# A six-layer decoder block on one core: one weight-preparation block, expert rows scattered to token order, row moments by VectorE's aggregation

## The chip, the cores and the metric

The kernel runs on one core of a Trainium2 chip. The metric is the device time of one execution in microseconds (us). TensorE (PE in the rows) multiplies matrices, VectorE (DVE), ScalarE (ACT) and GpSimd (POOL) work on tiles, SyncE (SP) issues most DMAs; each runs its own instruction list, and semaphores order them.

## The reference

`x` is 8 sequences of 256 tokens of 512 values, float32. Six layers follow one another, each closed by a layer norm over the 512 values of a row:

```python
x = _layernorm(x + _L0_attn_ref(x, ...))      # state-space layer, 32 heads of 64
x = _layernorm(x + _L0_xattn_ref(x, ctx, ctx))   # softmax over ctx products
x = _layernorm(x + _L0_ffn_ref(x, ...))       # fp8-quantised x, one 512x512 product
x = _layernorm(x + _L1_attn_ref(x, ...))      # differential attention, 16 heads
x = _layernorm(x + _L1_xattn_ref(8, 256, 512, decay, first, x, ctx))  # time recurrence
x = _layernorm(x + _L1_ffn_ref(x, ...))       # 8 experts, two per token
...
# _L0_attn_ref, first and last steps
zxbca = x @ W_in.T                             # W_in: 8224 x 512
y = (y - mu) * rsqrt(var + EPS) * gamma + beta # over 2048 values
return y @ W_out.T                             # W_out: 512 x 2048
...
# _L1_ffn_ref: top-2 of 8 experts, shares sum to 1
out = sum_s share_s * down_e(silu(gate_e(x)) * up_e(x))
```

## The kernel before

The layers run one after the other; each is a block of five instruction lists and works through the sequences b = 0 to 7 (two row tiles of 128 tokens each, `NT` = 2).

**Preparation.** Matrix products run in bf16 on a high and a low part of each float32 operand (`hi`, `lo`), so W_out and W_in are turned once at the start: TensorE transposes 128x128 pieces, four to a PSUM bank; ScalarE casts the bank to `hi`; VectorE subtracts to get `lo`. `prepare_out_projection` loads the four row blocks of W_out whole, and VectorE first weighs each of them with beta (L250, for the row sum that becomes `bw`) and with gamma (L253, in place, for the row sum that becomes `neg_gw`), 2048 columns at a time; only then are its 16 tiles turned. `prepare_in_projection` is a second block after it: 65 tiles, loaded in groups of four into two row buffers (`in_rows`, L286 and L290), each group reloaded once its tiles are turned. SP's first load of the second block is issued after the first block has ended.

**Layer norm.** `layernorm_moments` (called through `close_moments` or directly in `ssm_layer`) runs on VectorE: a bn_stats for each of the two row tiles (L51), then seven instructions of 128x2 elements (L53 to L59) that combine the statistics of even and odd columns to mean and variance. Each instruction waits for the one before it by a semaphore (`Steps`). One more (L103, L709) adds epsilon; GpSimd raises to -0.5; VectorE or ScalarE applies mean and root.

**Experts.** `time_layer` routes: GpSimd sends each token's number to its expert's place in `token_table` by indirect DMAs. `experts_layer` (tiles with `mo_`) reads 39 blocks of 128 token numbers, and for each block GpSimd gathers the rows of x (L2416), TensorE transposes them and does gate, up and down, ScalarE copies the result to `y` (two buffers), and SP stores it as block j of `expert_rows` (L2194). `find_goals` on VectorE works out where each token's two rows lie. When all blocks are stored, the combining part runs over the sequences: for each, GpSimd gathers the two rows of every token (`y0`, `y1`, four indirect DMAs of 128 rows), ScalarE weighs y0 (L2302), GpSimd adds it to x (L2445), VectorE adds y1 with its share (L2382) and takes the moments, GpSimd takes the root (L2439), ScalarE normalises (L2307), SP stores. x has three buffers here: sequence b + 3 is loaded when the store of sequence b has landed.

Of the kernel before, what the change touches and what calls it, by code (L numbers as in the profile page):

```python
# [145 lines left out]
def prepare_out_projection(k, ctx):  # L146
# [5 lines left out]
    k.d_col = sb("d_col", [P, PAIRS])  # L152
    with ExitStack() as local:
        tmp = lambda name, shape, dt=F32: local.enter_context(nc.sbuf_tensor(name, shape, dt))
        sem = lambda name: local.enter_context(nc.semaphore(name))
# [4 lines left out]
        rows_in, small_in, d_in, d_turned = [sem(f"out_rows_in{o}") for o in range(KT)], sem("small_in"), sem("d_in"), sem("d_turned")  # L160
        pool_step, ident_ready, const_ready = sem("pool_step"), sem("ident_ready"), sem("const_ready")
        beta_sum, weighted, turned, hi_done, lo_done, fold_done, fold_kept = (
            sem(x) for x in ("beta_sum", "weighted", "turned", "hi_done", "lo_done", "fold_done", "fold_kept"))
        block = local.enter_context(nc.Block())

        @block.sync
        def _(sp):
            sp.dma_start(d_rows[:], a["L0_attn_D"].rearrange("(j q) p -> j (q p)", q=2)).then_inc(d_in, 16)
            sp.dma_start(beta_bc[:], a["L0_attn_beta"].partition_broadcast(P)).then_inc(small_in, 16)
            sp.dma_start(gamma_bc[:], a["L0_attn_gamma"].partition_broadcast(P)).then_inc(small_in, 16)  # L170
            for o in range(KT):
                sp.dma_start(rows[:, o, :], a["L0_attn_W_out"][o * P:(o + 1) * P, :]).then_inc(rows_in[o], 16)

        @block.gpsimd
        def _(pool):
# [5 lines left out]
            pool.memset(k.zeros_b[:], 0.0).then_inc(pool_step, 1)  # L181
            pool.wait_ge(pool_step, 6)
# [14 lines left out]
        def _(pe):  # L197
            pe.wait_ge(ident_ready, 1)

            pe.wait_ge(d_in, 16)  # L200
            pe.transpose(bank[7][:, 0:PAIRS], d_rows[:], k.ident[0:PAIRS, 0:PAIRS]).then_inc(d_turned, 1)
            for o in range(KT):
                pe.wait_ge(weighted, o + 1)
                for q in range(4):
                    n = 4 * o + q
                    if n == 7:
                        pe.wait_ge(fold_kept, 1)
                    if n >= 8:
                        pe.wait_ge(lo_done, n - 7)
# [25 lines left out]
        def _(dve):  # L235
# [2270 lines left out]
```

## Time and profile before

| | us |
|---|---|
| median of three runs | 2716.6 (lowest 2714.3) |
| the profiled execution: its time | 2720.56 |
| its span, first to last instruction | 2718.8 |
| both preparation blocks | 0 to 120 |
| state-space layer | 120 to 1263 |
| context, its weights, quantised layer | 1263 to 1566 |
| attention | 1566 to 2083 |
| time recurrence | 2083 to 2434 |
| experts: plan and 39 blocks, then combining | 2434 to 2632.7, 2632.7 to 2718.8 |

Busy shares of the span: TensorE 75%, VectorE 67%, ScalarE 43%, GpSimd 34%; mean granted TensorE clock 0.853 of full speed. One execution was profiled; lines named L... are those of the kernel before. A row of the timeline gives start, duration, engine, line, operation, output and inputs, and in brackets how long the engine had been idle and what ended that.

### The profile page before, as it was taken

To read this page: it belongs to the slowest core of one execution; us is meant where nothing else is said; L and a number is where in the kernel's file an instruction comes from. 1 tells how busy PE (TensorE), PEld (TensorE's weight loads), DVE (VectorE), ACT (ScalarE), POOL (GpSimd) and SP (SyncE) were. 2 spreads that over 40 slices of the span, in tenths; PEclk is the share of its full clock that TensorE was granted. 3 is DMA by queue.
4 is the path that set the end of the run, shared out by engine and by line. 5 is a ranking of instruction groups with operands and counts; after the bars stand their busy time and mean duration, and the time that the engine had idled before them with its cause. 6 is when DMAs were issued, how large, how long until landed. Compare 5 with 4: busy or idle time off the path is not lost. (4 is left out here: it accounts for less than half of the span.)

```text
span 2718.8 us, 53177 instructions
## 1 busy us (share of the span) xinstructions
PE 2038.4 (75%) x17898; PEld 1455.6 (54%) x17898; DVE 1811.0 (67%) x3678; ACT 1181.1 (43%) x2804; POOL 929.9 (34%) x816
## 2 busy tenths in 40 slices
PE   4699999999999999995763589989984212209970
PEld 4578777878787878783321255556542112105530
DVE  5556757575757575754787847777875999954434
ACT  2444443444444444342334246666662544413432
POOL 0034444444444444443211201112112466542226
PEclk7799999999999999997885689899986555559985
DMA  4500000000000000003222210010002153223335
GB/s 182 182 1 1 24 0 23 0 23 0 23 0 23 0 23 0 17 0 127 103 90 84 102 38 9 24 40 31 16 16 79 62 77 68 72 66 105 117 112 189
DMA packets 76370, 146.51 MB, mean 54 GB/s; under 512 B 7512, under 2 KB 17025, under 8 KB 75489
## 3 DMA queue, kind: packets, MB, share of 16 engines
q1 hardware_dynamic: 69520, 126.46, 14.2%
q0 software_dynamic: 6736, 18.66, 2.3%
q8 instruction: 58, 0.95, 0.1%
q14 instruction: 56, 0.45, 0.1%
HBM read 109.60 MB, written 35.49 MB: 53 GB/s over the span
## 5 line engine op out<-in xcount | busy, mean ns | idle before, releaser
L733 POOL TENSOR_TENSOR ys_lo<-y,ys_hi 128x256 bf16<-128x256 f32 x128 | 86.1, 673 | 596.4 <-ACT ys_hi L599 596.4
L131 PE MATMUL bc_ps<-xt_hi,win_hi 128*128 128x256 bf16 x1024 | 279.8, 273 | 0.0
L131 PE MATMUL bc_ps<-xt_lo,win_hi 128*128 128x256 bf16 x1024 | 279.7, 273 | 0.0
L131 PE MATMUL bc_ps<-xt_hi,win_lo 128*128 128x256 bf16 x1024 | 279.6, 273 | 0.0
L728 POOL TENSOR_TENSOR mixs_lo<-mix,mixs_hi 128x768 bf16<-128x768 f32 x128 | 212.3, 1658 | 137.6 <-ACT mixs_hi L594 137.6
L591 ACT ACTIVATE decay<-decay 128x768 f32<-128x768 f32 x128 | 108.3, 846 | 287.2 <-DVE decay L633 287.2
L620 DVE TENSOR_TENSOR xv_lo<-xz_ps,xv_hi 128x256 bf16<-128x256 f32 x128 | 54.2, 423 | 210.7 <-ACT th L589 210.7
L131 PE MATMUL xz_ps<-win_hi,xt_hi 128*128 (+1 forms) x1024 | 178.1, 219 | 0.0
L131 PE MATMUL xz_ps<-win_lo,xt_hi 128*128 (+1 forms) x1024 | 178.1, 219 | 0.0
L131 PE MATMUL xz_ps<-win_hi,xt_lo 128*128 (+1 forms) x1024 | 178.1, 219 | 0.0
L633 DVE SCALAR_TENSOR_TENSOR decay<-e_ps,run_col,far 128x256 f32<-128x256 f32 (+1 forms) x512 | 177.5, 409 | 0.3
L617 DVE TENSOR_TENSOR bc_lo<-bc_ps,bc_hi 128x512 bf16<-128x512 f32 x128 | 88.3, 690 | 126.4 <-ACT bc_hi L586 123.1
L1576 DVE TENSOR_REDUCE at_neg_top<-at_s_ps 128x2 f32<-128x512 f32 (+1 forms) x192 | 123.4, 684 | 64.2 <-PE at_s_ps L1422 60.8
L588 ACT CAST xv_hi<-xz_ps 128x256 bf16<-128x256 f32 x128 | 47.7, 372 | 269.6 <-PE xz_ps L131 269.6
L131 PE MATMUL xz_ps<-xt_hi,win_hi 128*128 128x256 bf16 x512 | 139.6, 273 | 1.8 <-DVE st L678 1.8
L131 PE MATMUL xz_ps<-xt_lo,win_hi 128*128 128x256 bf16 x512 | 139.6, 273 | 0.0
L131 PE MATMUL xz_ps<-xt_hi,win_lo 128*128 128x256 bf16 x512 | 139.6, 273 | 0.0
L641 DVE TENSOR_TENSOR mix<-g_ps,decay 128x768 f32<-128x768 f32 x128 | 122.5, 957 | 22.3 <-ACT decay L591 21.3
L1686 POOL TENSOR_TENSOR at_rms<-at_ms,neg_half 128x16 f32<-128x16 f32 x16 | 48.9, 3058 | 236.1 <-DVE at_ms L1612 236.1
L594 ACT CAST mixs_hi<-mix 128x768 bf16<-128x768 f32 x128 | 106.5, 832 | 51.6 <-DVE mix L641 50.6
L1418 PE MATMUL at_s_ps<-at_keys,at_q 32*128 32x512 f32 (+1 forms) x512 | 120.8, 571 | 1.2 <-ACT at_prob_first L1512 1.2
L1512 ACT ACTIVATE at_prob_last<-at_s_ps,at_neg_top 128x256 f32<-128x256 f32 x256 | 118.5, 486 | 1.2 <-DVE at_neg_top L1576 0.4
(478 smaller groups left out, 6664.3 us busy)
## 6 DMA issues: line engine op xcount, KB each, us to landing
in_rows<-in_L_attn_W_in_dram SPq DMA_DIRECT2D x16, 1024.0 KB, 5.3
expert_rows<-mo_y SPq DMA_DIRECT2D x39, 256.0 KB, 2.0
out_rows<-in_L_attn_W_out_dram SPq DMA_DIRECT2D x4, 1024.0 KB, 11.8
x_sb<-in_x_dram SPq DMA_DIRECT2D x8, 512.0 KB, 4.3
res<-in_x_dram SPq DMA_DIRECT2D x8, 512.0 KB, 3.8
x_scratch<-res SPq DMA_DIRECT2D x8, 512.0 KB, 2.8
cx_x<-x_scratch SPq DMA_DIRECT2D x8, 512.0 KB, 5.6
cx_c<-in_ctx_dram SPq DMA_DIRECT2D x8, 512.0 KB, 6.5
```

The source lines that it names most:

```text
L131: last = pe.matmul(out, lhs[i], rhs[j], start=start and n == 0, stop=stop and n == len(PARTS) - 1, skip_group_check=not check)
L591: act.activation(decay[:], decay[:], ACT.Exp, scale=-1.0).then_inc(decay_done, 1)
L594: act.copy(mixs[0][:], mix[:]).then_inc(mix_hi, 1)
L617: dve.tensor_tensor(bc[1][:], flat(bc_ps[:]), bc[0][:], ALU.subtract).then_inc(bc_lo, 1)
L620: dve.tensor_tensor(xv[par][1][:], flat(xz_ps[:, 0:L]), xv[par][0][:], ALU.subtract).then_inc(xv_lo, 1)
L633: last = dve.scalar_tensor_tensor(decay[:, h, lo:hi], e_ps[:, h * L + i * P:(h + 1) * L], r_s, k.far[:, 0:hi - lo], ALU.subtract, ALU.max)
L641: dve.tensor_tensor(mix[:], g_v[:, :, 0:EW], decay[:], ALU.mult).then_inc(mix_done, 1)
L728: pool.tensor_tensor(mixs[1][:], mix[:], mixs[0][:], ALU.subtract).then_inc(mix_lo, 1)
L733: pool.tensor_tensor(ys[1][:], y[:], ys[0][:], ALU.subtract).then_inc(y_lo, 1)
L1418: pe.matmul(ps[:, g * width:(g + 1) * width], q[par][rs, m, i * P:(i + 1) * P], keys[par][rs, m, :, 0:(i + 1) * P], start=(g == 0), stop=F ...
L1512: last = act.activation(prob[i][p % 4][:, h, r, :], ps[:, c0:c0 + w], ACT.Exp, bias=neg_top[p % 4][:, col], accum_out=total[r][par][:, p, ...
L1576: dve.tensor_reduce(neg_top[p % 4][:, 4 * i + 2 * h:4 * i + 2 * h + len(parts)], ps[:].rearrange("p (g c) -> p g c", c=w), AX.X, ALU.max, ...
```

## The change

Three parts.

**One preparation block.** `prepare_projections` replaces both blocks. W_out is now loaded in four column groups of 512 and W_in in 16 groups of 512 rows, all through four row buffers `pr_rows`; 16 tiles of W_out and 65 of W_in pass through a ring of six banks. Gamma is a column after the turn, so ScalarE's copy and VectorE's subtraction apply it as a per-partition scale; its row sum is taken by TensorE from the split weights (`sum_weighted`, 32 products with a matrix of ones, interleaved with tiles 16 to 31). The beta sums stay on VectorE, as 16 instructions of 512 columns. The loops are written out.

**Moments by bn_aggr.** In all six layers the two bn_stats are issued without a wait between them; after one wait come a one-column memset, one bn_aggr for each row tile, and one wait.

**Scatter.** The table's entries now hold slot times 2048 plus token (empty places hold 4096 or more), so the block's numbers say where each result row belongs. GpSimd scatters each finished block of `y` into `expert_rows` in token order by one indirect DMA (empty places go to spare rows of their own), four steps behind its gathers. The combining part then reads y0 and y1 by plain loads from SP; GpSimd issues none. x has eight buffers, all loaded at the layer's start. Clearing the table takes two DMAs for one.

```diff
-MOMENT_STEPS = NT + 7
+MOMENT_STEPS = NT + 1
 def layernorm_moments(dve, step, rows, bn, mv):
     for i in range(NT):
-        step(dve.bn_stats(bn[:, i, :], rows[:, i, :]))
-    even, odd = bn[:, :, 1], bn[:, :, 4]
-    step(dve.tensor_tensor(mv[:, 2, :], even, odd, ALU.subtract))
-    step(dve.tensor_tensor(mv[:, 3, :], mv[:, 2, :], mv[:, 2, :], ALU.mult))
-    step(dve.tensor_tensor(mv[:, 2, :], bn[:, :, 2], bn[:, :, 5], ALU.add))
-    step(dve.scalar_tensor_tensor(mv[:, 1, :], mv[:, 3, :], DM / 4, mv[:, 2, :], ALU.mult, ALU.add))
-    step(dve.tensor_scalar(mv[:, 1, :], mv[:, 1, :], 1.0 / DM, None, ALU.mult))
-    step(dve.tensor_tensor(mv[:, 0, :], even, odd, ALU.add))
-    step(dve.tensor_scalar(mv[:, 0, :], mv[:, 0, :], 0.5, None, ALU.mult))
+        dve.bn_stats(bn[:, i, :], rows[:, i, :]).then_inc(step.sem, 1)
+    step.n += NT
+    dve.wait_ge(step.sem, step.before + step.n)
+    dve.memset(mv[:, 2, 0:1], 0.0)
+    for i in range(NT):
+        last = dve.bn_aggr(mv[:, 0:2, i], bn[:, i, :])
+    step(last)
...
+def prepare_projections(k, ctx):
...
+    SLOTS, RING = 4, 6
+    OUT_GROUPS, IN_GROUPS = PAIRS // 4, A0 // (4 * P)
+    GROUPS, OUT_TILES = OUT_GROUPS + IN_GROUPS, PAIRS
+    TILES_ALL = 4 * GROUPS + 1
...
+        w_in_v = w_in[0:A0, :].rearrange("(g i p) d -> p g i d", p=P, i=4)
+        w_out_v = a["L0_attn_W_out"].rearrange("(o p) (g c) -> p g o c", p=P, g=OUT_GROUPS)
...
+            def load_beta(g):
+                if g > 1:
+                    sp.wait_ge(beta_sum, KT * (g - 1))
+                sp.dma_start(beta_bc[g % 2][:], a["L0_attn_beta"][g * DM:(g + 1) * DM].partition_broadcast(P)).then_inc(beta_in[g % 2], 16)
+            for g in range(GROUPS):
+                if g >= SLOTS:
+                    sp.wait_ge(turned, 4 * (g - SLOTS + 1))
+                    if g - SLOTS < OUT_GROUPS:
+                        sp.wait_ge(beta_sum, KT * (g - SLOTS + 1))
+                sp.dma_start(rows[g % SLOTS][:], w_out_v[:, g] if g < OUT_GROUPS else w_in_v[:, g - OUT_GROUPS]).then_inc(rows_in[g % SLOTS], 16)
+                if g < 2:
+                    load_beta(g)
+                elif g == OUT_GROUPS - 1:
+                    load_beta(2)
+                    load_beta(3)
+            sp.dma_start(rate_rows[:], w_in[A0:PROJ, :]).then_inc(rate_in, 16)
...
+            def turn(n):
+                g, i = divmod(n, 4)
+                if n >= RING:
+                    pe.wait_ge(lo_done, n - RING + 1)
+                if g == GROUPS:
+                    pe.wait_ge(rate_in, 16)
+                elif i == 0:
+                    pe.wait_ge(rows_in[g % SLOTS], 16 * (g // SLOTS + 1))
+                ps, src = ring[n % RING], rows[g % SLOTS]
+                for t in range(KT):
+                    if g == GROUPS:
+                        last = pe.transpose(ps[:, t * H:(t + 1) * H], rate_rows[:, t * P:(t + 1) * P], k.ident[0:H, 0:H])
+                    elif g < OUT_GROUPS:
+                        last = pe.transpose(ps[:, t * P:(t + 1) * P], src[:, t, i * P:(i + 1) * P], k.ident[:])
+                    else:
+                        last = pe.transpose(ps[:, t * P:(t + 1) * P], src[:, i, t * P:(t + 1) * P], k.ident[:])
+                last.then_inc(turned, 1)
+            def sum_weighted(j):
+                pe.wait_ge(lo_done, j + 1)
+                for w in range(2):
+                    last = pe.matmul(gw_ps[:], ones_b[:], k.wout[w][:, j, :], start=(j + w == 0), stop=(j == PAIRS - 1 and w == 1))
+                return last
+            pe.wait_ge(ones_ready, 1)
+            for n in range(TILES_ALL):
+                turn(n)
+                if OUT_TILES <= n < OUT_TILES + PAIRS:
+                    last = sum_weighted(n - OUT_TILES)
+            last.then_inc(gw_done, 1)
...
+            act.wait_ge(cols_kept, 2)
+            for n in range(TILES_ALL):
+                (hi, _), ps, scale = tile_parts(n)
                 act.wait_ge(turned, n + 1)
-                act.copy(hi, ps).then_inc(hi_done, 1)
+                if scale is None:
+                    act.copy(hi, ps).then_inc(hi_done, 1)
+                else:
+                    act.activation(hi, ps, ACT.Copy, scale=scale).then_inc(hi_done, 1)
...
+            def weigh_beta(g):
+                dve.wait_ge(rows_in[g % SLOTS], 16)
+                dve.wait_ge(beta_in[g % 2], 16 * (g // 2 + 1))
+                for o in range(KT):
+                    dve.scalar_tensor_tensor(k.win[1][:, KT - 1, A0 - DM:A0], rows[g % SLOTS][:, o, :], 1.0, beta_bc[g % 2][:], ALU.mult, ALU.mult,
+                                             accum_out=b_part[:, o, g:g + 1]).then_inc(beta_sum, 1)
+                    dve.wait_ge(beta_sum, KT * g + o + 1)
+            for n in range(TILES_ALL):
+                (hi, lo), ps, scale = tile_parts(n)
+                if n % 4 == 0 and n < OUT_TILES:
+                    weigh_beta(n // 4)
+                dve.wait_ge(hi_done, n + 1)
...
+                    dve.scalar_tensor_tensor(lo, ps, scale, hi, ALU.mult, ALU.subtract).then_inc(lo_done, 1)
...
+                if n == OUT_TILES:
+                    dve.tensor_reduce(b_col[:], b_part[:], AX.X, ALU.add).then_inc(beta_total, 1)
+            dve.wait_ge(gw_done, 1)
+            dve.tensor_scalar(k.neg_gw[:], gw_ps[:], -1.0, None, ALU.mult).then_inc(fold_kept, 1)
+            dve.wait_ge(bw_done, 1)
+            dve.tensor_copy(k.bw[:], col_ps[:]).then_inc(fold_kept, 1)
...
+            step(pool.iota(token[:], [[ROOM, 2], [P, TILES]], base=0, channel_multiplier=1))
+            step(pool.iota(no_token[:], [[1, P]], base=2 * ROOM, channel_multiplier=0))
...
         def _(sp):
-            def load(b):
+            for b in range(B):
+                sp.dma_start(x[b][:], rows(x_in, b)).then_inc(x_loaded[b], 16)
+            for i in range(2):
+                sp.wait_ge(y_stored[i], 16 * ((BLOCKS - i + 1) // 2))
+            def fetch(b):
                 if b > 2:
-                    sp.wait_ge(stored[b % 3], 16 * (b // 3))
-                sp.dma_start(x[b % 3][:], rows(x_in, b)).then_inc(x_loaded[b % 3], 16)
-            for b in range(3):
-                load(b)
-            for j in range(BLOCKS):
-                sp.wait_ge(y_kept, j + 1)
-                sp.dma_start(ys[j * P:(j + 1) * P, :], y[j % 2][:]).then_inc(y_stored[j % 2], 16)
+                    sp.wait_ge(first_added, b - 2)
+                sp.dma_start(y0[b % 3][:], rows(ys, b)).then_inc(y0_in[b % 3], 16)
+                if b > 2:
+                    sp.wait_ge(summed, b - 2)
+                sp.dma_start(y1[b % 3][:], rows(ys, B + b)).then_inc(y1_in[b % 3], 16)
+            def store(b):
+                sp.wait_ge(ln_done, NT * (b + 1))
+                sp.dma_start(rows(x_out, b), x[b][:]).then_inc(stored, 16)
             for b in range(B):
-                sp.wait_ge(ln_done, NT * (b + 1))
-                sp.dma_start(rows(x_out, b), x[b % 3][:]).then_inc(stored[b % 3], 16)
-                if b + 3 < B:
-                    load(b + 3)
-            for i in range(3):
-                sp.wait_ge(stored[i], 16 * ((B - i + 2) // 3))
+                fetch(b)
+                if b > 3:
+                    store(b - 4)
+            for b in range(B - 4, B):
+                store(b)
+            sp.wait_ge(stored, 16 * B)
...
+            step(dve.tensor_copy(code[:], xt_ps[1][:, 0:BLOCKS]))
+            step(dve.tensor_scalar(token[:], code[:], float(ROOM), -float(ROOM), ALU.is_ge, ALU.mult))
+            step(dve.tensor_tensor(token[:], token[:], code[:], ALU.add))
+            dve.tensor_scalar(rows_i[:], token[:], ROOM - 1.0, None, ALU.min).then_inc(rows_known, 1)
+            step(dve.scalar_tensor_tensor(spare[:], code[:], 2.0 * ROOM, jspare[:], ALU.is_ge, ALU.mult))
+            dve.tensor_tensor(goal_i[:], code[:], spare[:], ALU.add).then_inc(goal_known, 1)
...
             pool.wait_ge(rows_known, 1)
-            for j in range(BLOCKS):
-                if j > 1:
-                    pool.wait_ge(turned, j - 1)
-                gather(xg[j % 2][:], x_in, rows_i[:, j:j + 1], gathered[j % 2])
-            pool.wait_ge(goal_known, 1)
-            for i in range(2):
-                pool.wait_ge(y_stored[i], 16 * ((BLOCKS - i + 1) // 2))
-            def fetch(b):
-                if b > 2:
-                    pool.wait_ge(first_added, b - 2)
-                for i in range(NT):
-                    gather(y0[b % 3][:, i, :], ys, goal_i[:, 0, NT * b + i:NT * b + i + 1], y0_in[b % 3])
-                if b > 2:
-                    pool.wait_ge(summed, b - 2)
-                for i in range(NT):
-                    gather(y1[b % 3][:, i, :], ys, goal_i[:, 1, NT * b + i:NT * b + i + 1], y1_in[b % 3])
+            def scatter(j):
+                pool.wait_ge(y_kept, j + 1)
+                pool.indirect_dma_start(ys, bass.IndirectOffsetOnAxis(ap=goal_i[:, j:j + 1], axis=0), y[j % 2][:], None).then_inc(y_stored[j % 2], 16)
+            AHEAD = 4
+            for j in range(BLOCKS + AHEAD):
+                if j < BLOCKS:
+                    if j > 1:
+                        pool.wait_ge(turned, j - 1)
+                    gather(xg[j % 2][:], x_in, rows_i[:, j:j + 1], gathered[j % 2])
+                if j == 1:
+                    pool.wait_ge(goal_known, 1)
+                if j >= AHEAD:
+                    scatter(j - AHEAD)
```

On VectorE at the start of the program, the first preparation block before (out_rows is W_out, fold_col the row sums):

```order
L244 COPY d_col<-out_bank 128x16
L250 SCALAR_TENSOR_TENSOR unused,fold_col<-out_rows,beta_bc 128x2048
L253 SCALAR_TENSOR_TENSOR out_rows,fold_col<-out_rows,gamma_bc 128x2048
L250 SCALAR_TENSOR_TENSOR unused,fold_col<-out_rows,beta_bc 128x2048
L253 SCALAR_TENSOR_TENSOR out_rows,fold_col<-out_rows,gamma_bc 128x2048
L241 TENSOR_TENSOR wout_lo<-out_bank,wout_hi 128x4x128 x4
```

The same place now, up to the end of the one block:

```order
L289 COPY d_col<-pr_col 128x16
L289 COPY g_col<-pr_col 128x16
L297 SCALAR_TENSOR_TENSOR win_lo,b_part<-pr_rows,beta_bc 128x512 x4
L308 SCALAR_TENSOR_TENSOR wout_lo<-pr_bank,g_col,wout_hi 128x512 x4
...
L306 TENSOR_TENSOR win_lo<-pr_bank,win_hi 128x4x128 x63
L306 TENSOR_TENSOR win_lo<-pr_bank,win_hi 128x4x32
L312 TENSOR_SCALAR neg_gw<-pr_gw 128x512
L314 COPY bw<-pr_col 128x512
```

The pass with gamma is gone, the beta pass is cut into pieces of 512, and the tiles of W_in follow those of W_out directly.

On GpSimd in the experts' layer before (mo_xg are gathered rows of x, mo_y_0 to mo_y_2 the gathered results), from the blocks into the combining part:

```order
L2416 DMA mo_xg<-x_scratch,mo_rows_i 128x512 x39
L2416 DMA mo_y_0<-expert_rows,mo_goal_i 128x512 x4
L2416 DMA mo_y_1<-expert_rows,mo_goal_i 128x512 x4
L2445 TENSOR_TENSOR mo_x<-mo_x,mo_y_0 128x1024
L2416 DMA mo_y_2<-expert_rows,mo_goal_i 128x512 x4
L2445 TENSOR_TENSOR mo_x<-mo_x,mo_y_1 128x1024
L2439 TENSOR_TENSOR mo_rstd<-mo_var,neg_half 128x2
```

The same place now, the last blocks and the first sequences:

```order
L2399 DMA mo_xg<-x_scratch,mo_rows_i 128x512
L2405 DMA expert_rows<-mo_y,mo_goal_i 9088x512
L2399 DMA mo_xg<-x_scratch,mo_rows_i 128x512
L2405 DMA expert_rows<-mo_y,mo_goal_i 9088x512 x5
L2425 TENSOR_TENSOR mo_x<-mo_x,mo_y_0 128x1024
L2425 TENSOR_TENSOR mo_x<-mo_x,mo_y_1 128x1024
L2421 TENSOR_TENSOR mo_rstd<-mo_var,neg_half 128x2
```

A scatter stands behind each gather from the fifth on, and no gather is left between the adds.

On VectorE, the moments of one sequence in the combining part, before:

```order
L51 BN_STATS mo_bn<-mo_x 128x6 x2
L53 TENSOR_TENSOR mo_mv<-mo_bn 128x2
L54 TENSOR_TENSOR mo_mv<-mo_mv 128x2
L55 TENSOR_TENSOR mo_mv<-mo_bn 128x2
L56 SCALAR_TENSOR_TENSOR mo_mv<-mo_mv 128x2
L57 TENSOR_SCALAR mo_mv<-mo_mv 128x2
L58 TENSOR_TENSOR mo_mv<-mo_bn 128x2
L59 TENSOR_SCALAR mo_mv<-mo_mv 128x2
L103 TENSOR_SCALAR mo_var<-mo_mv 128x2
```

And now:

```order
L51 BN_STATS mo_bn<-mo_x 128x6 x2
L54 MEMSET mo_mv 128x1
L56 BN_AGGR mo_mv<-mo_bn 128x2 x2
L101 TENSOR_SCALAR mo_var<-mo_mv 128x2
```

Seven small instructions have become three, and the same holds in the other five layers.

## Rows read from the trace of the kernel before

**Rows 1.** Windows: length; busy PE, PEld, DVE, ACT, POOL; clock, DMA share, GB/s.
```profile
0.00:120.00 120.00, 63.59 (x341) 58.76 (x341) 71.77 (x100) 46.35 (x82) 2.84 (x16) 0.76 0.52 193
120.00:1263.00 1143.00, 1104.67 (x12528) 892.99 (x12528) 730.81 (x1649) 469.43 (x920) 497.42 (x536) 0.99 0.03 11
1346.43:1365.11 18.68, 14.07 (x65) 6.69 (x64) 16.02 (x32) 8.29 (x15) 4.90 (x3) 0.91 0.32 113
1511.54:1524.23 12.69, 7.16 (x24) 2.89 (x24) 11.36 (x18) 4.01 (x5) 3.05 (x2) 0.63 0.36 135
1566.00:2083.00 517.00, 451.01 (x2944) 274.11 (x2944) 363.32 (x808) 313.83 (x1248) 73.06 (x32) 0.89 0.07 24
2250.30:2290.59 40.29, 8.65 (x61) 7.34 (x61) 37.91 (x51) 18.51 (x27) 25.23 (x11) 0.50 0.37 79
```

**Rows 2.** Timeline of the preparation, DVE and PE.
```profile
11.10 2.29 DVE L250 SCALAR_TENSOR_TENSOR unused<-out_rows,beta_bc 128x2048 bf16<-128x2048 f32 x1 [8.06 <-DMA out_rows<-in_L_attn_W_out_dram]
...
20.20 2.48 DVE L241 TENSOR_TENSOR wout_lo<-out_bank,wout_hi 128x512 bf16<-128x512 f32 x4
20.34 1.97 PE L211 MATMUL out_bank<-ident,out_rows 128*128 128x128 f32 x16 [0.99 <-DVE out_rows L253]
...
27.28 3.67 PE L211 MATMUL out_bank<-ident,out_rows 128*128 128x128 f32 x16 [4.97 <-DVE out_rows L253]
```

**Rows 3.** DMA issues of the page: KB each, median us to landing.
```profile
in_rows<-in_L_attn_W_in_dram SPq DMA_DIRECT2D x16, 1024.0 KB, 5.3
```

**Rows 4.** Chain of work that ended last: 512-column products in the experts' blocks.
```profile
2473.79 1.29 PE mo_y_ps L131 x6
```

**Rows 5.** Timeline of DVE in the context layer.
```profile
1340.92 0.15 DVE L965 TENSOR_SCALAR cx_neg_top<-cx_top 128x1 f32<-128x1 f32 x1
1340.99 0.15 DVE L969 RECIPROCAL cx_inv<-cx_total 128x1 f32<-128x1 f32 x1
...
1346.43 1.42 DVE L51 BATCH_NORM_STATS2 cx_bn<-cx_res 128x6 f32<-128x512 f32 x2
...
1349.27 0.17 DVE L103 TENSOR_SCALAR cx_var<-cx_mv 128x2 f32<-128x2 f32 x1
```

**Rows 6.** Timeline of POOL and DVE in the quantised layer.
```profile
1512.43 2.35 POOL L1197 TENSOR_TENSOR ff_res<-ff_res,b_ffn 128x1024 f32<-128x1024 f32 x1 [8.15 <-DMA ff_res<-x_scratch]
1513.00 1.80 DVE L53 TENSOR_TENSOR ff_mv<-ff_bn 128x2 f32<-128x2 f32 x1
```

**Rows 7.** PE's waits in the attention layer: us in total, times, longest us.
```profile
PE at_tr_ps L1431 <- DVE at_mixed L1593: 25.8, 16, 4.7
```

**Rows 8.** Timeline of POOL in the experts' blocks.
```profile
2613.51 0.94 POOL L2416 DMA_INDIRECT mo_xg<-x_scratch,mo_rows_i  x1 [3.60 <-PE mo_xt_ps L2215]
```

**Rows 9.** Landing of the 39 gathers of x rows (tile mo_xg).
```profile
DMA to landing us min/median/max: 3.1/3.3/4.0
```

**Rows 10.** Landing of the 32 indirect writes to the token table (L2122).
```profile
L2122 POOL DMA_INDIRECT token_table<-te_token,te_goal_i x32: 954/1020/2997, 2176.1 to 2426.9; - x32
...
DMA to landing us min/median/max: 3.3/6.7/21.6
```

**Rows 11.** Timeline of the combining part: POOL and DVE.
```profile
2645.18 2.36 POOL L2445 TENSOR_TENSOR mo_x<-mo_x,mo_y 128x1024 f32<-128x1024 f32 x1
...
2655.24 0.73 POOL L2439 TENSOR_TENSOR mo_rstd<-mo_var,neg_half 128x2 f32<-128x2 f32 x1
2655.32 1.41 DVE L2382 SCALAR_TENSOR_TENSOR mo_x<-mo_y,ex_share,mo_x 128x512 f32<-128x512 f32 x2 [3.06 <-POOL mo_x L2445]
...
2705.03 2.34 POOL L2445 TENSOR_TENSOR mo_x<-mo_x,mo_y 128x1024 f32<-128x1024 f32 x1 [5.14 <-DMA mo_x<-x_scratch]
```

**Rows 12.** Chain of work that ended last, combining part.
```profile
2632.10 0.59 ACT mo_y L2287
...
2661.43 4.31 DMA out_dram<-mo_x
2665.76 4.68 DMA mo_x<-x_scratch
```

More of the change, by code:

```diff
@@ L166, in _ @@
         @block.sync
         def _(sp):
[L168 to L172, printed above, removed]
+            for n, name in enumerate(("D", "gamma")):
+                src = a[f"L0_attn_{name}"]
+                sp.dma_start(col_rows[:, n, :], src.rearrange("(j q) p -> j (q p)", q=2) if n == 0 else src.rearrange("(j p) -> j p", p=P)
+                             ).then_inc(cols_in, 16)
@@ L198, in _ @@
             pe.wait_ge(ident_ready, 1)
-            pe.wait_ge(d_in, 16)
-            pe.transpose(bank[7][:, 0:PAIRS], d_rows[:], k.ident[0:PAIRS, 0:PAIRS]).then_inc(d_turned, 1)
-            for o in range(KT):
[L203 to L209, printed above, removed]
-                    for i in range(4):
-                        last = pe.transpose(bank[n % 8][:, i * P:(i + 1) * P],
-                                            rows[:, o, (4 * q + i) * P:(4 * q + i + 1) * P], k.ident[:])
-                    last.then_inc(turned, 1)
@@ L215, in _ @@
[L215 to L225 removed]
+            pe.wait_ge(cols_in, 32)
@@ new lines, in _ @@
+            for n in range(2):
+                last = pe.transpose(col_ps[:, n * PAIRS:(n + 1) * PAIRS], col_rows[:, n, :], k.ident[0:PAIRS, 0:PAIRS])
+            last.then_inc(cols_turned, 1)
+            def turn(n):
[15 more added lines that the diff above has]
+                last.then_inc(turned, 1)
@@ new lines, in _ @@
+            pe.wait_ge(beta_total, 1)
+            pe.wait_ge(cols_kept, 2)
+            for o in range(KT):
+                last = pe.matmul(col_ps[:, o * P:(o + 1) * P], b_col[:, o:o + 1].to_broadcast([P, P]),
+                                 k.ident[:], start=(o == 0), stop=(o == KT - 1), skip_group_check=True)
+            last.then_inc(bw_done, 1)
+        def tile_parts(n):
+            if n < OUT_TILES:
+                return [w[:, n, :] for w in k.wout], ring[n % RING][:], g_col[:, n:n + 1]
+            m = n - OUT_TILES
+            width = P if n < TILES_ALL - 1 else H
+            return ([w[:, :, m * P:m * P + width] for w in k.win],
+                    ring[n % RING][:, 0:KT * width].rearrange("p (t c) -> p t c", t=KT), None)
@@ L1801, in _ @@
             sp.wait_ge(const_step, CONST_STEPS)
-            sp.dma_start(table.rearrange("(r c) o -> r (c o)", r=P), no_token[:]).then_inc(cleared, 16)
+            for r in range(0, TABLE, P):
+                n = min(P, TABLE - r)
+                sp.dma_start(table[r * P:(r + n) * P, :].rearrange("(r c) o -> r (c o)", c=P), no_token[0:n, :]).then_inc(cleared, 16)
             load(1)
@@ L2336, in _ @@
             dve.tensor_copy(of_block_i[:], of_block[:]).then_inc(blocks_known, 1)
-            step(dve.scalar_tensor_tensor(shift[:], first[:], float(P), num_e[:], ALU.mult, ALU.subtract))
             dve.wait_ge(ids_in, 16)
@@ L2357, in gate @@
                 dve.scalar_tensor_tensor(h[j % 2][:], gated[j % 2][:], 0.5, gu_ps[j % 2][:, F:2 * F], ALU.mult, ALU.mult).then_inc(h_done, 1)
-            def find_goals():
-                step = Steps(dve, goal_steps)
-                step(dve.tensor_tensor(k.place[:], k.place[:], row_of(shift, TILES), ALU.add))
-                for s in range(2):
-                    step(dve.tensor_tensor(chosen[:], k.place[:], k.hot[s][:], ALU.mult))
-                    step(dve.tensor_reduce(goal[:, s, :], chosen[:], AX.X, ALU.add))
-                dve.tensor_copy(goal_i[:], goal[:]).then_inc(goal_known, 1)
             split_x(0)
@@ L2406, in _ @@
             step(pool.iota(jrow[:], [[1, BLOCKS], [0, EXPERTS]], base=0, **flat))
+            step(pool.iota(jspare[:], [[P, BLOCKS]], base=0, **flat))
             step(pool.memset(firsts[:], 1.0))
```

191 lines of the change are left out of this document (45 added, 146 removed).

## The prediction, made before the changed kernel was run

> **What bounds the kernel now.** I read the windows first, stage by stage, then the timeline inside each stage that the change touches. [rows 1] shows five regimes. From 120 to 1263 us TensorE is busy 1104.67 of 1143 us: whatever VectorE saves there is hidden. In the context layer (one period of 18.68 us), the quantised layer (12.69) and the time recurrence (40.29) VectorE is busy 16.02, 11.36 and 37.91 us, so it sets the pace, and what it saves comes off the span. In the attention TensorE leads (451 of 517 us), but it waits 25.8 us in 16 places for VectorE's mixing [rows 7]. The first 120 us have no full engine: VectorE 71.77, TensorE 63.59, the DMA engines 0.52. They wait for one another in turn: VectorE starts at 11.10 us, after 8.06 us idle, when the first of the four large loads lands; TensorE sits 4.97 us behind VectorE's wide passes [rows 2]; and W_in is asked for only when W_out is done. The last stage starts when the last block is copied, at 2632.7 us [rows 12], and runs to 2718.8: its adds on GpSimd begin at 2645.18 and 2705.03 for the first and the eighth sequence [rows 11], a period of 59.85 / 7 = 8.55 us, set by a loop that stores x (4.31), loads the next x into its buffer (4.68) [rows 12], adds and normalises, and by four gathers a sequence on GpSimd.
>
> **Preparation.** I add up VectorE's new list. Its first data are a group of 1 MB (landing 5.3 us after the issue [rows 3]) issued third, at about 1.7, and a quarter megabyte of beta: start at about 8. A wide pass costs 2.29 us for 2048 columns, 1.1 ns a column [rows 2]; two float32 tiles of 512 columns cost half of 1.41 [rows 11], 0.71, and with its accumulator and the wait I take 0.8. Sixteen beta pieces: 12.8. The eight wide passes they replace cost 18.3. A tile costs 2.48 / 4 = 0.62 [rows 2], with a scale taken as the same: 81 tiles, 50.2. The ends (first tile's way in, fold, two copies): 1.5. Sum 8 + 12.8 + 50.2 + 1.5 = 72.5 us, if VectorE never waits. DMA: the window's 193 GB/s at a share of 0.52 [rows 1] make 371 GB/s when full, so 1.05 MB take 2.8 us, and 20 groups with the beta 59 us: under VectorE, though SP stands at the fourth beta piece until the second group is weighed, about 17 us, before it may issue W_in. TensorE: a tile costs 1.97 / 4 = 0.49 at 2.4 GHz and 3.67 / 4 = 0.92 at 1.2 GHz [rows 2]; the new products with the ones cost 1.29 / 6 = 0.215 each at 2.4 GHz [rows 4], 0.43 a tile for 16 tiles. All: 47 us at the higher level, 89 at the lower. Over the 16 tiles that carry them it needs 0.92 a tile against VectorE's 0.62; at the granted 0.76 of before [rows 1] that is 1.21, so 19.4 us against 9.9, less some 3 that it is ahead: plus 6.5. I take 79 us in place of 120: **41 saved**. Ends: 47.5 (never late) and 21 (1.2 GHz throughout: 24 until W_in's first group is there, 16 tiles of 1.78, 49 of 0.92, 1.5, so 99). The state-space layer still waits for its first x, as before.
>
> **Moments.** Before, from the end of the two bn_stats (1346.43 + 1.42) to the start of the epsilon step at 1349.27 pass 1.42 us [rows 5], seven steps of 0.2. Now there are three instructions, unstepped. Two small ones with no wait between them start 0.07 apart (1340.92, 1340.99 [rows 5]): 0.07 + 0.07 + 0.17 + a wait of 0.03 = 0.34, and the second bn_stats starts up to 0.1 earlier. I take **1.1 a sequence**, since bn_aggr reads six elements. No trace of before shows a bn_aggr: if each takes as long as a bn_stats (0.7 [rows 5]), 1.5 us stand where 1.42 stood, and nothing is gained; at 0.2 apiece stepped, 0.8. Context: 8 x 1.1 = 8.8. Time: 8.8. Quantised: there L53 takes 1.80, until the bias add on GpSimd (1512.43 + 2.35) ends at 1514.78 [rows 6]; the memset and bn_aggr have at most one large operand in SBUF and could pass it, but the root queues behind the bias add on GpSimd: 1.2 each, 9.6. Attention: the moments stand just ahead of the tops of the next sequence, for which TensorE waits in part: 0.75 each, 6. State space: only the last sequence, 1.1. Sum **34.3**, the bounds 0 and 40. Only this term needs no luck with clocks or queues.
>
> **Experts, ahead of the blocks.** SP now issues eight loads of x at the layer's start instead of three: 4.2 MB, 11 us of full DMA, beside the read of the numbers and the first gather (3.3 us [rows 9]). VectorE needs three more stepped instructions (0.6) before the first gather, GpSimd one more iota (0.2). I take **3 us lost**, 0.8 if the queues share fairly, 8 if the two small reads wait behind the loads. What the change takes off VectorE here (the goals) lay beside TensorE.
>
> **Experts, the blocks.** TensorE sets the step: GpSimd issues a gather for 0.94 and idles 3.60 [rows 8], 4.54 in all. The scatter goes into that idle time: its `y` is copied some 3 us after the gather's release, and 0.94 end 0.6 before the next. If it takes the 3.0 that an indirect write took at worst [rows 10], the next gather is 1.5 late, but that has two steps to land in, 9.1 less 0.94 and 3.3. Cost **0**. A buffer of `y` is needed again 9.1 us after its copy, less 0.8 for waits and copy: a scatter may take 8.3 us to land. The gathers of the same size took 3.1 to 4.0 [rows 9].
> The Trainium skill, "SBUF — State Buffer", section "SBUF: two separate sides", says that descriptors of a DMA issued by GpSimd are written by GpSimd, and that VectorE's two-port instructions lock it out meanwhile, and advises issuing from SP: against this move. By it every scatter could take the 3.0; the trace has such a case [rows 10], and the sum would be the same.
>
> **Combining.** The last scatter is issued at 2632.8, lands 3.3 to 4 later [rows 9], against a plain store; SP loads y0 (about 4.5, as x's load [rows 12], with its issue), ScalarE weighs 1.3: first add at 2642.5 instead of 2645.18, 2.7 saved. After that neither gathers nor loads of x are in the loop. GpSimd: add 2.36, root 0.73, gaps: 3.3. VectorE: 1.41 for y1, 1.42 statistics, 0.34, 0.17, the offset: 3.7. DMA: three pieces of half a megabyte in 371 GB/s: 4.2. VectorE's y1 step and GpSimd's add both read two tiles in SBUF, and such pairs have waited for one another [rows 6]: 2.36 + 1.41 = 3.8 if they alternate. I take **4.5** a period, above all four: 7 x 4.05 = 28.4. The end, from the last add to the last store, took 2718.8 - 2705.03 = 13.8 and loses 1.1. Sum **32.2**; with periods of 4.0 and 6.8, 35.7 and 16.
>
> **Sum.** 41 + 34.3 - 3 + 32.2 = 104.5 us off the profiled execution's 2720.56 (span 2718.8 and 1.8 around it): 2616. That execution is 0.15% above the runs' median of 2716.6; on the median's scale 2612.
>
> **Rivals.**
> 1. The moments are no shorter, because bn_aggr takes a bn_stats's time: 70 us saved, 2647. Against it: six elements of input where bn_stats has 512. Chance 8%.
> 2. TensorE stays at 1.2 GHz in the preparation: 84 saved, 2632. For it: 0.76 granted before; against: it will be busier. 12%.
> 3. VectorE and GpSimd block each other in the combining part: GpSimd's next add slips between the two y1 instructions, the second waits 2.36, the period is 3.7 + 2.36 + gaps = 6.8: 88 saved, 2628. For it: 1.80 in place of 0.16 [rows 6]; against: the root (0.73) lies between two adds and lets VectorE start first. 15%.
> The Trainium skill, same page, "Who interferes with whom", has this as a rule: the pair of ports is held for a whole instruction by whoever starts first; the trace agrees (L53 ends with GpSimd's add).
> 4. Slower: the scatters land late. `y` has two buffers, so with a landing of D a step takes (D + 0.8) / 2, and ScalarE's copy, then TensorE, wait for it. From 8.3 us it costs, at 13.6 (39 blocks x 2.7) the whole gain is gone. The table's writes took up to 21.6 [rows 10]; at that, 11.2 a step, 260 lost, 2872. Against it: those ran beside VectorE's long scans, and their rows are 4 bytes. 3%.
>
> **How the numbers follow.** The forecast, all terms near my values: 62%, 2612. Two of the small cases together, or a wrong placing of the stages, lie between 2640 and 2665. A measurement here tells some 2%, 54 us: faster by that is under 2662, which only rival 4 and heaps of the others miss. The range must hold 8 in 10: low, with 47, 38 and 35 less 1, 119 saved, 2597 on the median's scale; high, up to rival 1, some 2650. I give 2594 to 2650. Faster 0.92, same 0.05, slower 0.03.
>
> **What would show it.** In the changed kernel the state-space layer's first x should be asked for at 75 to 85 us; the moments should take 0.3 to 0.5 us between statistics and epsilon, and the periods shrink to about 17.6, 11.5 and 39.2; the blocks should keep 4.54; the adds of the combining part should be 4 to 5 us apart and the first 10 us after the last copy. Wrong would make it: bn_aggr of 0.5 us or more, a TensorE that is busy all through the preparation at 1.2 GHz, scatters landing after 8.3 us, or a first block that starts more than 8 us later after the plan.

## The result and the profile after

The changed kernel's median is 2618.88 us over four runs (2615.88 to 2625.13), that of the kernel before 2718.88: a ratio of 0.9641, interval 0.9614 to 0.9667. One of the four runs of the kernel before took 7428.91 us; it stands in that median, but the ratio uses the other three (2714.3 to 2721.15). The prediction was 2612 us with a range of 2594 to 2650. The profiled execution took 2625.13 us, its span is 2623.4.

The stages below begin where SP issues the first load of each (the combining part where the last block is copied):

| stage, us | before | after | saved | predicted |
|---|---|---|---|---|
| preparation | 119.99 | 75.74 | 44.2 | 41 |
| state space | 1145.27 | 1160.52 | -15.2 | 1.1 |
| context, weights | 187.53 | 181.01 | 6.5 | 8.8 |
| quantised | 113.73 | 102.01 | 11.7 | 9.6 |
| attention | 519.20 | 506.98 | 12.2 | 6 |
| time recurrence | 349.35 | 339.84 | 9.5 | 8.8 |
| experts' plan and blocks | 197.62 | 200.24 | -2.6 | -3 |
| combining | 86.11 | 57.06 | 29.1 | 32.2 |
| span | 2718.8 | 2623.4 | 95.4 | 104.5 |

By the medians the prediction was 7 us low, in this one execution 9. But one row has the wrong sign, by 16 us. The windows after, in the order of [rows 1] (the same columns; preparation, state space, one period each of context and quantised layer, attention, one period of the recurrence):

```profile
0.00:75.74 75.74, 54.88 (x364) 46.02 (x366) 63.29 (x118) 45.82 (x82) 2.98 (x17) 0.93 0.84 293
75.74:1236.26 1160.52, 1104.57 (x12401) 897.38 (x12528) 722.67 (x1617) 469.98 (x920) 497.05 (x536) 0.98 0.04 12
1324.22:1341.67 17.45, 13.13 (x56) 5.78 (x56) 15.03 (x29) 7.39 (x14) 4.90 (x3) 0.90 0.33 120
1476.62:1487.48 10.86, 6.45 (x25) 2.70 (x24) 9.76 (x15) 4.10 (x5) 3.05 (x2) 0.66 0.40 145
1519.28:2026.26 506.98, 442.22 (x2936) 267.41 (x2944) 355.53 (x776) 314.03 (x1248) 73.05 (x32) 0.91 0.07 26
2148.06:2187.11 39.05, 8.66 (x61) 7.35 (x61) 36.91 (x46) 18.50 (x27) 25.22 (x11) 0.50 0.41 81
```

**Preparation.** VectorE starts at 8.95 us. Of the 66.8 us that are left it is busy for 63; the granted clock is 0.93, where [rows 1] had 0.76. Three groups of the timeline (VectorE; answers [rows 2]):

```profile
8.95 0.69 DVE L297 SCALAR_TENSOR_TENSOR win_lo<-pr_rows,beta_bc 128x512 bf16<-128x512 f32 x1 [5.32 <-DMA beta_bc<-in_L_attn_beta_dram]
11.89 2.73 DVE L308 SCALAR_TENSOR_TENSOR wout_lo<-pr_bank,g_col,wout_hi 128x512 bf16<-128x512 f32 x4
58.06 2.49 DVE L306 TENSOR_TENSOR win_lo<-pr_bank,win_hi 128x512 bf16<-128x512 f32 x4 [0.23 <-ACT win_hi L281]
```

**Moments.** One sequence in the context layer (VectorE; answers [rows 5]): from the end of the statistics to the epsilon step pass 0.32 us in place of 1.42, and the two statistics, without a wait between them, take 1.29 in place of 1.42.

```profile
1334.77 1.29 DVE L51 BATCH_NORM_STATS2 cx_bn<-cx_res 128x6 f32<-128x512 f32 x2
1336.10 0.18 DVE L56 BATCH_NORM_AGGREGATE cx_mv<-cx_bn 128x2 f32<-128x6 f32 x1
1336.13 0.06 DVE L54 MEMSET cx_mv<- 128x1 f32 x1
1336.19 0.15 DVE L56 BATCH_NORM_AGGREGATE cx_mv<-cx_bn 128x2 f32<-128x6 f32 x1
1336.38 0.17 DVE L101 TENSOR_SCALAR cx_var<-cx_mv 128x2 f32<-128x2 f32 x1
```

**State space.** TensorE's busy time looks unchanged (1104.57 against 1104.67 us), yet the layer is longer. The two sums are not quite alike, as the trace now holds 12401 of its products and held 12528 before. The waits of TensorE in it (total, times, longest) begin with one that nothing in the profile ends, "issue":

```profile
PE bc_ps L129 <- issue: 15.7, 6, 3.1
PE bc_ps L450 <- DMA x_sb<-in_x_dram: 5.8, 1, 5.8
```

And the DMA queues of the layer (packets, MB, share) show an instruction queue, q8, with 65 packets of 16 KB:

```profile
q8 instruction: 65, 1.06, 0.4%
```

In the kernel before it was, in the same layer:

```profile
q8 instruction: 20, 0.33, 0.1%
```

Five sequences hold nine each now; in the kernel before there was none from 400 to 1100 us, the length of five sequences. A middle sequence, from one store of res to the next, took 139.7 us before and takes 143.1 now:

```profile
404.84:547.91 143.07, 138.05 (x1554) 112.19 (x1568) 90.62 (x203) 58.71 (x115) 62.18 (x68) 0.99 0.04 12
```

Behind the wait TensorE also runs slower for a while: in this sequence it waits 3.07 us until 507.54, and the granted clock is 0.50 (the level of 1.2 GHz) from 508 to 510 us and 1.00 again from 512.

TensorE's program in this layer is a hardware loop over the sequences, and the change doesn't touch it. But the preparation ahead of it is written out now, so the loop lies elsewhere in the program.

**Attention.** TensorE's first wait of [rows 7], 25.8 us, is 14.7 now; its wait for ScalarE's copy of the mixed tile (at_mixed_t) is 19.4 us, before 12.3:

```profile
PE at_tr_ps L1410 <- DVE at_mixed L1572: 14.7, 15, 1.9
```

**Experts.** The token numbers are read beside eight loads of x: 5.54 us from the issue to VectorE's cast, before 2.33 (2440.74 to 2443.07). The scatters take 0.976 us of GpSimd and land after 2.7 us (the 39 of L2405):

```profile
2372.02 0.96 POOL L2395 DMA_INDIRECT mo_ids<-token_table,mo_source_i  x1 [3.71 <-DVE mo_source_i L2320]
2377.56 0.22 DVE L2326 CAST mo_ids_f<-mo_ids 39x128 f32<-39x128 int32 x1 [5.10 <-DMA mo_ids<-token_table,mo_source_i]
```

```profile
L2405 POOL DMA_INDIRECT expert_rows<-mo_y,mo_goal_i x39: 958/976/994, 2396.0 to 2566.6; - x39
...
DMA to landing us min/median/max: 2.7/2.7/3.3
```

The first product of a block starts 16.62 us after the layer's start (before 12.96), and from there to the last copy pass 183.6 us (before 184.7): the blocks lost nothing.

**Combining.** The first add comes 8.6 us after the last copy, and from the third on the adds are 5.28 us apart [rows 11: 8.55]. One period of the timeline, without VectorE's statistics of the next sequence:

```profile
2594.39 0.15 DVE L56 BATCH_NORM_AGGREGATE mo_mv<-mo_bn 128x2 f32<-128x6 f32 x1
2594.43 2.34 POOL L2425 TENSOR_TENSOR mo_x<-mo_x,mo_y 128x1024 f32<-128x1024 f32 x1 [1.60 <-ACT mo_y L2290]
2594.58 2.22 DVE L101 TENSOR_SCALAR mo_var<-mo_mv 128x2 f32<-128x2 f32 x1
2596.71 0.15 DVE L2374 SCALAR_TENSOR_TENSOR mo_off<-mo_mv,mo_rstd 128x2 f32<-128x2 f32 x1
2596.80 1.41 DVE L2364 SCALAR_TENSOR_TENSOR mo_x<-mo_y,ex_share,mo_x 128x512 f32<-128x512 f32 x2
2596.87 1.24 POOL L2421 TENSOR_TENSOR mo_rstd<-mo_var,neg_half 128x2 f32<-128x2 f32 x1
2596.89 1.52 ACT L2295 ACTIVATE mo_x<-mo_x,mo_off,mo_rstd 128x512 f32<-128x512 f32 x2 [2.54 <-DVE mo_off L2374]
...
2598.32 1.32 ACT L2290 ACTIVATE mo_y<-mo_y,ex_share 128x512 f32<-128x512 f32 x2
...
2599.71 2.34 POOL L2425 TENSOR_TENSOR mo_x<-mo_x,mo_y 128x1024 f32<-128x1024 f32 x1 [1.60 <-ACT mo_y L2290]
```

Read it as a ring: the add starts 0.15 us ahead of the epsilon step (L101), which then takes 2.22 us in place of 0.17 and ends with the add. Behind it stands the offset, behind that ScalarE's normalising, behind that the weighing of the next y0, and for this the next add waits: 2.28 + 0.18 + 1.43 + 1.39 = 5.28.

### The profile page after: what moved, and what is told of

The parts are those of the page before. It is cut to its first block and busy times, and to the rows that moved or that the text cites. A ratio compares the mean times of both kernels' runs of the same rounds, so it can differ in the third digit from the quotient of the medians.

```text
span 2623.4 us, 52256 instructions
## 1 busy us (share of the span) xinstructions
PE 2007.9 (77%) x17755; PEld 1437.5 (55%) x17923; DVE 1765.6 (67%) x3502; ACT 1180.8 (45%) x2804; POOL 939.9 (36%) x825
## 5 line engine op out<-in xcount | busy, mean ns | idle before, releaser
L129 PEld LDWEIGHTS bc_ps<-xt_hi,win_hi 128*128 (+1 forms) x1024 | 101.6, 99 | 28.7 <-issue 17.2
```

What stands on the lines that cost most here:

```text
L129: last = pe.matmul(out, lhs[i], rhs[j], start=start and n == 0, stop=stop and n == len(PARTS) - 1, skip_group_check=not check)
```

## The experiments

**1 and 2. Is it the place of the loop?** Nothing but the number of instructions ahead of the loop is changed, once in each kernel, in opposite directions of the effect.

```diff
 # experiment 1, changed kernel, prepare_projections, TensorE
             pe.wait_ge(ident_ready, 1)
+            for _ in range(138):
+                pe.wait_ge(ident_ready, 1)
 # experiment 2, kernel before, prepare_out_projection, TensorE
             pe.wait_ge(ident_ready, 1)
+            for _ in range(200):
+                pe.wait_ge(ident_ready, 1)
```

Counted as two such waits to an instruction, these are 69 and 100 instructions; no trace shows that count.

> The changed kernel with 138 extra waits on an event that has long come, at the very start of TensorE's list, while it waits for the first load: 69 instructions more ahead of the state-space layer, nothing else. Theory 1 (the state-space loop of TensorE lies in another place of the instruction memory than before, and no longer stays there from one sequence to the next): the place is moved back by 69 instructions to where it stood before, modulo 256; the instruction queue carries about 20 packets in the state-space layer instead of 65, the waits of 3.1 us on issue are gone, a sequence takes 139.7 us instead of 143.1, and the kernel comes out about 15 us under the changed kernel: some 0.958 of the kernel before instead of 0.964. Theory 2 (the layer is longer because VectorE's moments or the start of the layer changed, or the clock was lower in that one execution): 143.1 us a sequence as without the waits, 0.964, or 0.1% more for the added waits.

> The kernel before with 200 extra waits on an event that has long come, at the start of TensorE's list: 100 instructions more ahead of the state-space layer, nothing else. Theory 1 (place of the loop): the loop is pushed over the next border of a fetched piece, so the instruction queue carries about 65 packets in the state-space layer instead of 20, TensorE waits 3 us on issue in the middle sequences, these take 143.1 us instead of 139.7, and the kernel is about 15 us slower than before, 1.0055. Theory 2 (the change's own instructions made the layer longer): 139.7 us a sequence and 1.000, at most 1.002 if the waits cost time at the start.

Experiment 1: 2606.75 us, 0.9599 of before (0.9580 to 0.9618). Its state-space layer takes 1144.91 us, 15.6 less than in the changed kernel; the medians differ by 12.1. Queue and a middle sequence:

```profile
q8 instruction: 20, 0.33, 0.1%
```

```profile
403.42:543.14 139.72, 136.57 (x1554) 111.20 (x1568) 90.55 (x203) 58.73 (x115) 62.17 (x68) 1.00 0.03 11
```

Experiment 2: 2739.12 us, 1.0078 (1.0057 to 1.0098). Its layer takes 1159.81 us, 14.5 more than before. The whole is 22.6 slower by the medians, more than the 15 expected; in the trace 3.6 of the rest stand in the quantised layer, and their cause is open. TensorE's waits and the queue:

```profile
PE bc_ps L131 <- issue: 14.2, 5, 3.1
```

```profile
q8 instruction: 66, 1.08, 0.4%
```

Added waits repair the one kernel and damage the other, by the same 15 us in this layer, with the same packets: theory 1. It is the place, not what the instructions do. The loss of a sequence is not the wait alone: in the middle sequence shown TensorE is busy 138.05 us in the changed kernel and 136.57 in experiment 1, for the same 1554 products, so about 1.5 of the 3.35 us are products at the lower clock; the rest is the wait, less what other waits became shorter. The Trainium skill, "Runtime: NRT & Kernel Launch", section "Instruction fetch mechanics", says that instructions come in pieces of 16 KB, that TensorE has room for 128 KB, and that a taken branch whose target isn't there waits for a fetch; the packets of 16 KB and the wait once a sequence agree, and nine packets a sequence are one piece more than that room holds. The same section speaks of a window of two pieces; here the measurement differs, since a loop that needs nine when it is fetched anew runs five sequences without a packet in the kernel before. Which piece was missing was not measured.

**3. The moments alone.** The kernel before with the new `layernorm_moments` only (the first hunk of the change).

> The kernel before with the moments by bn_aggr alone. The prediction's terms: context 8.8, quantised 9.6, attention 6, time 8.8, experts' end 1.1 (there it was counted with the combining), state space 1.1: 34 us, 0.9873. Theory A (all that the layers between state space and experts gained in the changed kernel comes from the moments): context and weights 6.5, quantised 11.7, attention 12.2, time 9.5, so 40 us, 0.985, with an attention of 507 us. Theory B (half of the attention's gain is TensorE's clock, which happened to be granted differently): an attention of 513 us or more, and 34 us in all. On both theories the state-space layer keeps 1145 us, as TensorE's list is not changed.

Measured: 2674.46 us, 0.9848 (0.9826 to 0.9870), 42 us saved. (The trace is of the fastest of its four executions, 51 us under the trace of before; 5.9 of these lie in the preparation, which this kernel doesn't change: 114.09 us, at a granted clock of 0.87, for 119.99 at 0.76.) State space 1143.96 us. Attention 506.93:

```profile
1540.13:2047.06 506.93, 442.58 (x2936) 267.74 (x2944) 355.53 (x776) 314.10 (x1248) 73.08 (x32) 0.91 0.07 26
```

Theory A: the attention's gain comes with the moments; theory B, a clock that only happened to differ, falls. All traces of this study agree: four executions with the old moments (before, experiments 2, 4 and 5) have an attention of 518.7 to 526.3 us, TensorE busy 448 to 456, clock 0.88 to 0.89, and waits for at_mixed of 25.7 to 27.2; six with the new ones (after, experiments 1, 3, 6, 7, 8) have 500.9 to 507.0, 439 to 443, 0.91 to 0.93, and 14.6 to 18.0. So the moments are worth some 12 to 25 us here, 18 on the mean. Of these 18, 11 are TensorE's busy time, at the higher granted clock, and only 7 its idle time: the wait for at_mixed falls by some 11, but the wait for ScalarE's at_mixed_t rises from 11.8 to 13.5 us to 16.5 to 19.4. That the clock rises because TensorE waits less is the likely reading; the runs show only that both go together.

**4. The preparation alone.** The kernel before with `prepare_projections` only.

> The kernel before with the one preparation block alone. Theory 1 (place of the loop): the state-space layer's first x is asked for at 75.7 us instead of 120, and the layer takes 1160 us instead of 1145 with about 65 packets on the instruction queue: 29 us saved, 0.9893. Theory 2 (the layer's loss came with the moments): first x at 75.7, layer 1145, 44 us saved, 0.9838.

Measured: 2697.0 us, 0.9923 (0.9901 to 0.9945). The first x is asked for at 76.59 us, 43.4 earlier, and the layer takes 1158.56 us:

```profile
76.59:1235.15 1158.56, 1101.00 (x12401) 895.60 (x12528) 731.38 (x1649) 469.43 (x920) 497.29 (x536) 0.98 0.04 12
```

The loss of 13.3 us comes with the preparation, as theory 1 said, with old moments. The whole saves 8 us less than expected; in the trace 7 of these are an attention of 526.27 us, the longest of all, in a layer that this kernel doesn't change. Why it differs from the 518.7 of experiment 2 is open.

**5. The experts' change alone.**

> The kernel before with the experts' change alone (scatter into token order, plain loads, eight buffers of x), moments and preparation as before. Theory A (the parts add up): the experts' layer takes 26 us less than 283.7, the rest is as before: 0.990. Against the changed kernel the moments are missing in the combining part, but if GpSimd's add and VectorE's held epsilon step set its period, the period stays near 5.3 us with seven stepped instructions as well. Theory B (VectorE's list sets the period): it grows by the 1.1 us of the old moments to 6.4, and the layer saves only 19 us, 0.993.

Measured: 2703.07 us, 0.9937 (0.9912 to 0.9962); the layer takes 268.62 us, 15.1 saved, where theory A had 26 and theory B 19: the combining part saves 18.4, but the first product of the blocks starts 4.0 us later. From the third add on the period is 6.5 to 6.7 us, theory B's number. GpSimd's add:

```profile
2669.14 2.34 POOL L2446 TENSOR_TENSOR mo_x<-mo_x,mo_y 128x1024 f32<-128x1024 f32 x1 [1.64 <-ACT mo_y L2311]
```

It holds the second step of the old moments on VectorE until it ends:

```profile
2669.29 2.20 DVE L54 TENSOR_TENSOR mo_mv<-mo_mv 128x2 f32<-128x2 f32 x1
...
2672.61 0.16 DVE L2395 SCALAR_TENSOR_TENSOR mo_off<-mo_mv,mo_rstd 128x2 f32<-128x2 f32 x1
```

The steps behind the held one lie in the ring as well, and make it longer by 1.2. So moments and scatter are worth more together (26.4 us in this layer) than apart (15.1, and 4.1 in experiment 3).

**6. Break the ring.** On experiment 1's kernel, ScalarE weighs one sequence further ahead of its normalising.

```diff
-            for b in range(B + 2):
+            for b in range(B + 3):
                 if b < B:
                     weigh(b)
-                if b > 1:
-                    close(b - 2)
+                if b > 2:
+                    close(b - 3)
```

> The shifted kernel of the first experiment, with ScalarE's list in the combining part in another order: the weighing of a sequence's y0 stands ahead of the normalising of the sequence three before, no longer two before. Theory A (the period of 5.28 us is a ring: GpSimd's add holds VectorE's epsilon step for 2.2 us until it ends, behind that the offset, then ScalarE normalises 1.5 and only then weighs the next y0 1.3, for which the next add waits): the next add no longer waits for the normalising, the period falls to 3.8 to 4.5, and the kernel by 6 to 9 us to about 2599, 0.957. Theory B (add and the large y1 step alternate on the memory side that GpSimd and VectorE share, 2.34 and 1.41 with root and gaps, whatever ScalarE's order): the period stays at 5 us or more and the time within 2 us of 2607, 0.960.

Measured: 2601.78 us, 0.9569 (0.9542 to 0.9595). The adds are 3.66 us apart, and 3.9 to 4.2 at the end:

```profile
2571.69 2.34 POOL L2427 TENSOR_TENSOR mo_x<-mo_x,mo_y 128x1024 f32<-128x1024 f32 x1
2571.84 1.29 DVE L51 BATCH_NORM_STATS2 mo_bn<-mo_x 128x6 f32<-128x512 f32 x2
2573.27 0.15 DVE L56 BATCH_NORM_AGGREGATE mo_mv<-mo_bn 128x2 f32<-128x6 f32 x1
2573.45 0.61 DVE L101 TENSOR_SCALAR mo_var<-mo_mv 128x2 f32<-128x2 f32 x1
2574.14 1.24 POOL L2423 TENSOR_TENSOR mo_rstd<-mo_var,neg_half 128x2 f32<-128x2 f32 x1
2575.36 2.34 POOL L2427 TENSOR_TENSOR mo_x<-mo_x,mo_y 128x1024 f32<-128x1024 f32 x1
```

Theory A: the next add follows the root directly, the epsilon step is held for 0.61 us instead of 2.22, because the statistics run beside the add unhindered, and theory B falls. From the last copy to the end pass 49.8 us, against 57.0 in experiment 1. The medians differ by 5.0 us, and the intervals of the two ratios overlap, so it is the trace that decides here and not the time. What is left of the period is GpSimd's own list without a pause, 2.34 for the add and 1.24 for the root. The root took 0.73 where it started ahead of VectorE's y1 step [rows 11], and takes 0.69 for the last sequence; here it starts just behind that step. So add and y1 step still take turns, and 2.34 + 1.41 = 3.75 is near the period. The Trainium skill, "SBUF — State Buffer", section "Who interferes with whom", has the rule that the pair of ports is held for a whole instruction; the held step, which ends with the add each time, agrees.

**7. The loads of x later.** On experiment 1's kernel.

```diff
+            sp.wait_ge(gathered[0], 16)
             for b in range(B):
                 sp.dma_start(x[b][:], rows(x_in, b)).then_inc(x_loaded[b], 16)
```

> The shifted kernel with the eight loads of x in the experts' layer issued when the first gather has landed. Theory A (the 3.7 us that the start of the blocks lost are the loads of x, beside which the read of the numbers takes 5.1 us instead of 1.8, and 1 us of added steps): the numbers come after 1.8 to 2.4 us again, the first product of the blocks starts 13.7 us after the layer's start instead of 16.6, and the blocks keep 4.54 us. Theory B (the read is late for another reason, the scattered table's form): it stays at 5 us.

One execution: 2608.86 us, which alone tells nothing against experiment 1. The start of the layer does:

```profile
2359.00 0.96 POOL L2398 DMA_INDIRECT mo_ids<-token_table,mo_source_i  x1 [3.71 <-DVE mo_source_i L2323]
2361.27 0.22 DVE L2329 CAST mo_ids_f<-mo_ids 39x128 f32<-39x128 int32 x1 [1.83 <-DMA mo_ids<-token_table,mo_source_i]
```

The numbers are there after 2.27 us, and the first product starts 13.4 us after the layer's start (2353.12) instead of 16.6: theory A. Of the 3.7 us that the start had lost, 3.2 were the loads.

**8. Both.** The edits of 6 and 7 together.

> The shifted kernel with both, the weighing ahead and the loads of x after the first gather. Theories A of both: 9 to 12 us under the shifted kernel's 2607, so 2595 to 2598, 0.956 of the kernel before. Theories B of both: 2607, 0.960.

Measured: 2597.35 us, 0.9555 (0.9534 to 0.9575), the fastest kernel of the study; theories A. Against experiment 1 it is 9.4 us by the medians, and in its trace the layer's first product starts 13.4 us after the layer's start and the adds are 3.66 us apart, 4.1 to 4.4 at the end.

## Why the prediction was right, and where it was wrong

**The preparation** was right: 75.7 us for 79. VectorE's list has the tiles at 0.62 [58.06, four in 2.49] and, with a scale, at 0.68; a beta piece costs 0.73 where I took 0.8. TensorE's lateness was put at 6.5 us by a clock of 0.76; at the granted 0.93 VectorE lost some 4 us in all after its start. Rival 2 (1.2 GHz throughout) fell.

**The moments** were right in mechanism: bn_aggr takes 0.15 to 0.18 us, the gap 0.32 for the 0.34 that I summed up, and the periods are 17.45, 10.86 and 39.05 where I gave 17.6, 11.5 and 39.2. Rival 1 fell. The term was too small by the attention: 6 us by VectorE's own saving, measured 12 and more. The step missed that TensorE, which waits for VectorE there, gains in clock as well; so this term did hang on a clock, though I had written that it needs no luck with clocks.

**The state-space layer** is the step that failed: "only the last sequence, 1.1". I costed the preparation by the work it does, and the layer behind it by its unchanged list, not by where that list now lies: 15.2 us lost. No rival had it. The range was wide enough for it: 16 us more than 2612 is 2628. That the median came within 7 us of the forecast is luck, as preparation (3), attention (6) and the quantised layer (2) came out better than their terms by 11 in all.

**Ahead of the blocks** 3 us were predicted and 3.7 lost, for the reason given: the reads stand beside 4.2 MB of x (experiment 7). **The blocks** cost nothing, as said; no scatter took the 3.0 us of the worst indirect write, and none landed later than 3.3 us, so rival 4 never came near its 8.3.

**Combining** was predicted at 4.5 us a period and measured at 5.28. From the first add to the eighth pass 35.3 us, not 31.5; the first comes 1.2 earlier than predicted, and in all 3.1 of the 32.2 are missing. I had the shared port as rival 3, but in the wrong place: I asked whether the add slips between the two large y1 instructions (it does once, for the first sequence), and forgot the small epsilon step, whose 0.17 us becomes 2.22 and lies in a ring that runs through ScalarE. My list of four separate loads, each under 4.5, had no term for that ring; the 3.8 that I gave for add and y1 in turns is about the 3.66 that experiment 6 leaves when the ring is broken.

## What to carry to other kernels

When code ahead of a hardware loop grows or is written out, look at the instruction queue's packets inside the loop before and after; if they rise by the same count each pass, shift the loop by some instructions and time it. Where several engines take turns, add up the ring and not only each engine's load: one small instruction that a neighbour holds counts with the neighbour's length. And move small reads on which a stage waits ahead of large loads that nobody needs yet.

## What the runs showed of the hardware

- A loop of TensorE may run for five sequences without one instruction packet or fetch nine in each, by its place alone: 1145 against 1160 us in the layer, with a wait of 3.1 us once a pass, and a granted clock of 0.50 behind the wait (508 to 510 us).
- Beside GpSimd's add of 128x1024 float32 (2.34 us), VectorE's tensor_scalar (2.22 for 0.17) and tensor_tensor (2.20 for 0.16) on 128x2 elements in SBUF were held until its end; bn_stats (1.29 for two) and bn_aggr (0.15) were not. GpSimd's root on 128x2 elements took 1.24 when it started just behind VectorE's y1 step, and 0.69 to 0.73 when it started ahead of it or alone.
- Two bn_stats without a wait between them take 1.29 us instead of 1.42.
